# Sliding-window attention layers: half of the heads take their softmax another way, and the next layer's weights arrive in pieces

**Profiler page.** The page is one execution under the profiler, slowest core; times in us unless marked ns, Lnnn a source line. Parts: engine busy times, 40 slices in busy tenths (PEclk is TensorE's granted clock), DMA queues, the critical chain, the costliest instruction groups (busy, mean ns, idle before and its releaser), DMA issues.

```text
span 3961.9 us, 142401 instructions
## 1 busy us (share of the span) xinstructions
PE 3643.4 (92%) x52352; PEld 2871.7 (72%) x52352; DVE 3019.6 (76%) x4585; ACT 3038.1 (77%) x7930; POOL 2579.7 (65%) x3226
## 2 busy tenths in 40 slices
PE   5997999958999999999999999999999999999995
PEld 3775788846777777777777777777777777777774
DVE  6886444447888887887888887888878888788883
ACT  3664666637888888888888888888888888788883
POOL 3554333337777777777777777777777777777771
PEclk9997999979999999999999999999999999999997
DMA  2000000001211112111121111211112111111111
GB/s 93 0 0 4 1 0 0 0 22 25 55 40 33 36 43 56 37 35 37 38 56 39 34 40 37 57 33 40 36 38 59 34 36 39 39 36 38 36 38 42
DMA packets 128657, 134.74 MB, mean 34 GB/s; under 512 B 72001, under 2 KB 81474, under 8 KB 127170
## 3 DMA queue, kind: packets, MB, share of 16 engines
q1 hardware_dynamic: 128066, 126.85, 13.0%
HBM read 24.05 MB, written 2.10 MB: 7 GB/s over the span
## 4 chain that ended last, share of the span: by engine, by line
PE 58%; issue 12%; POOL 7%; DVE 7%; ACT 7%; DMA 4%; SPq 4%; DVEq 0%; ACTq 0%; POOLq 0%
PE bank L1489 6%; PE bank L1808 6%; PE bank L1769 5%; PE bank L1792 5%; PE bank L1491 5%; PE bank L1490 5%; PE bank L1819 4%; DVE tu L1300 3%; PE bank L1640 3%; POOL rsb L635 3%; SPq L480 2%; ACT P L970 2%; POOL P L673 2%; PE bank L1654 2%; PE bank L1677 2%
## 5 line engine op out<-in xcount | busy, mean ns | idle before, releaser
L635 POOL TENSOR_TENSOR rsb<-tu 128x512 f32<-128x512 f32 x768 | 1012.2, 1322 | 188.7 <-DVE tu L1300 125.1
L1300 DVE TENSOR_TENSOR tu<-bank,tabs 128x1024 f32<-128x1024 f32 x768 | 917.9, 1220 | 179.1 <-POOL rsb L635 61.9
L970 ACT ACTIVATE P<-bank,nb,rn 128x64 f32<-128x64 f32 x3072 | 961.8, 454 | 14.3 <-POOL nb L657 14.2
L1489 PE MATMUL bank<-W_high,yTh 128*128 128x512 f32 x1152 | 535.4, 465 | 53.8 <-DVE tu L1300 36.6
L673 POOL TENSOR_TENSOR P<-P,ri 128x1024 f32<-128x1024 f32 x192 | 367.7, 1915 | 297.1 <-DVE ri L1335 294.1
L1769 PE MATMUL bank<-ident,rsb 128*128 128x128 f32 x3072 | 458.5, 280 | 8.2 <-POOL rsb L666 6.6
L1491 PE MATMUL bank<-W_high,yTl 128*128 128x512 f32 x1152 | 458.7, 398 | 0.0
L1490 PE MATMUL bank<-W_low,yTh 128*128 128x512 f32 x1152 | 458.1, 398 | 0.1
L1769 PEld LDWEIGHTS bank<-ident,rsb 128*128 128x128 f32 x3072 | 352.8, 142 | 109.7 <-issue 56.4
L666 POOL TENSOR_TENSOR rsb<-rsb,rn 128x512 f32<-128x512 f32 x384 | 401.5, 1051 | 14.1 <-issue 10.2
L1819 PEld LDWEIGHTS bank<-W,OT 128*128 128x128 f32 x3072 | 371.2, 192 | 21.4 <-issue 2.4
(11 more groups left out here) (160 smaller groups left out, 8039.5 us busy)
## 6 DMA issues: line engine op xcount, KB each, us to landing
QP<-PTs SPq DMA_DIRECT2D x672, 64.0 KB, 2.0
V<-PTs SPq DMA_DIRECT2D x672, 64.0 KB, 2.0
W<-attn_w_dram SPq DMA_DIRECT2D x5, 1536.0 KB, 7.3
xs<-XB SPq DMA_DIRECT2D x48, 128.0 KB
xs<-XB SPq DMA_DIRECT2D x48, 127.0 KB
W<-attn_w_dram SPq DMA_DIRECT2D x5, 512.0 KB, 4.0
F<-up_w_dram SPq DMA_DIRECT2D x6, 384.0 KB, 7.5
XA<-x_dram SPq DMA_DIRECT2D x4, 512.0 KB, 6.1
```

The source lines that it names most:

```text
L635: pool.tensor_tensor(r, t[:, 0], t[:, 1, :, ::-1, :], ALU.add).then_inc(C.rsum.sem, 1)
L970: e = act.activation(pv[:, h], SPS[r][:, c * 2 * WIN:(c + 1) * 2 * WIN].rearrange("t (b k) -> t b k", b=2), ACT.Exp, bias=nb[:, r * 8 + c: ...
L1300: dve.tensor_tensor(t, ps, tb, ALU.mult).then_inc(C.rotated.sem, 1)
L1489: pe.matmul(out, a_high, b_high, start=True, stop=False)
```

**Starting point.**

| what | value |
|---|---|
| time, median of 3 runs | 3957.8 us (3950.27 to 3960.21) |
| the profiled execution's own time | 3963.7 us |
| its span | 3961.9 us |
| TensorE busy, of the span | 3643.4 us (92%) |
| VectorE, ScalarE, GpSimd busy | 3019.6, 3038.1, 2579.7 us |
| the six layers | from about 900 us to the end |
| idle of TensorE with a releaser, 930 to 3900 us | 155.6 us in all |
| ScalarE copy of 128x512, mean of one (2000 to 2500 us) | 641 ns |

**Computes.**

```python
for i in range(6):
    x = attn_layer(shift_tokens(x), Wqkv[i], q_scale[i], k_scale[i], Wo[i]) + x
    x = ffn_layer(shift_tokens(x), ln_g[i], ln_b[i], W1[i], b1[i], W2[i], b2[i]) + x

# attn_layer: 16 heads of 64, windows of 32 that also see the 32 keys before them
q = l2norm(q) * qs;  k = l2norm(k) * ksc          # then both are rotated by position
sim  = einsum('bhwie,bhwje->bhwij', bq, bk2) * 8.0
sim  = where(mask, -max, sim)
attn = softmax(sim, -1)                            # row maximum taken off first
out  = einsum('bhwij,bhwje->bhwie', attn, bv2)
return out @ Wo
# ffn_layer: layer norm, two products to 341 columns, gelu gate, one product back
```

**Change tried.** Three things. For heads 8 to 15 (chunk 1 of the queries) GpSimd now divides out the query's length too; VectorE subtracts the row maximum from their scores while it writes them to the probability tile (`below`, twice a unit), and one plain `Exp` over 512 columns finishes them (`exps_rest`). Heads 0 to 7 keep eight `Exp` with scale and bias. Every engine has a new list of steps. The weights for the next layer are fetched as six pieces of 512 columns in groups 2 to 7 and the feed-forward's as two pieces in groups 4 and 6; the output weight is loaded one place later in the queue, behind the last unit's `spread`.

```diff
                 def exps_heads(w, r):
                     act.wait_ge(C.bias.sem, C.bias.of(n, r + 1))
+                    act.wait_ge(C.below.sem, C.below.of(n, r + 1))
-                    for c in range(8):
+                    for c in range(4):
...
+                def exps_rest(w):
+                    n, p = w.n, w.p
+                    act.wait_ge(C.below.sem, C.below.of(n, 2))
+                    pv = PL[p].rearrange("t (b k) -> t b k", b=2)[:, :, 8 * WIN:16 * WIN]
+                    act.activation(pv, pv, ACT.Exp).then_inc(C.prob.sem, 1)
...
+                def below(w, r):
+                    n, p = w.n, w.p
+                    dve.wait_ge(C.rowmax.sem, C.rowmax.of(n, r + 1))
+                    pv = PL[p].rearrange("t (b c r k) -> t c r b k", b=2, c=8, r=2)[:, 4:8, r]
+                    dve.tensor_tensor(pv, SPS[r][:, BANK // 2:BANK].rearrange("t (c b k) -> t c b k", c=4, b=2),
+                                      mx[:, r * 8 + 4:(r + 1) * 8].unsqueeze(2).unsqueeze(3).to_broadcast([T, 4, 2, WIN]),
+                                      ALU.add).then_inc(C.below.sem, 1)
...
                 # GpSimd's list of steps, new in each group of four units (u = -1, 0, 1 and -2)
+                    t.unit(unit_length, 0, 1)
...
                 # TensorE, transpose_qk
-                    if i >= 2:
-                        pe.wait_ge(C.normed.sem, C.normed.of(n, i - 1))
+                    if i:
+                        pe.wait_ge(C.normed.sem, C.normed.of(n, i))
...
                 # TensorE, scores
+                    pe.wait_ge(C.below.sem, C.below.before(n, 2))
                     pe.wait_ge(C.prob.sem, C.prob.before(n, 2))
...
             def turns(t):
+                t.unit(spread, -4)
+                t.refill_up(load_wo, 1)
                 t.block(shift_state, -2)
                 t.unit(spread, -3)
                 t.unit(spread, -2)
                 t.unit(spread, -1)
-                t.unit(spread, 0)
-                t.refill(load_wo)
...
-                sp.dma_start(W[:, 0:QKV], attn_w[bass.ds(l + 1, 1), :, 0:QKV]...)
-                sp.dma_start(F1[:, :], up_w[bass.ds(l + 1, 1)]...)
+            def next_weights(l, g):
+                if g == 2:
+                    sp.wait_ge(attnw_split, l * QKV_CHUNKS + QKV_CHUNKS)
+                a = (g - 2) * BANK
+                sp.dma_start(W[:, a:a + BANK], attn_w[bass.ds(l + 1, 1), :, a:a + BANK]...)
+                if g == 4:
+                    sp.wait_ge(ffnw_split, l + 1)
+                if g in (4, 6):
+                    a = (g - 4) // 2 * FFP
+                    sp.dma_start(F1[:, a:a + FFP], up_w[bass.ds(l + 1, 1), :, a:a + FFP]...)
```

More of the change, by code:

```diff
@@ L419, in all_layers @@
                 turns(Group(0, None, g, "entry"))
-                if between and g == 2:
-                    between(0)
+                if between and g >= 2:
+                    between(0, g)
             def later(layer, before):
@@ L425, in later @@
                     turns(Group(layer, before, g, "layer"))
-                    if between and g == 2:
-                        between(layer)
+                    if between and g >= 2 and not (isinstance(layer, int) and layer == LAYERS - 1):
+                        between(layer, g)
             with nc.Fori(0, LAYERS - 2 if between else LAYERS - 1, engines=[eng.engine], hint_back_edge=True) as i:
@@ L508, in turns @@
                 t.unit(spread, -1)
-                t.unit(spread, 0)
-                t.refill(load_wo)
[L512 to L520, removed]
+            def next_weights(l, g):
+                if g == 2:
+                    sp.wait_ge(attnw_split, l * QKV_CHUNKS + QKV_CHUNKS)
+                    hold(sp)
+                a = (g - 2) * BANK
+                sp.dma_start(W[:, a:a + BANK], attn_w[bass.ds(l + 1, 1), :, a:a + BANK].rearrange("o p n -> p (o n)"))\
+                  .then_inc(attnw_in, 16)
+                if g == 4:
+                    sp.wait_ge(ffnw_split, l + 1)
+                    hold(sp)
+                if g in (4, 6):
+                    a = (g - 4) // 2 * FFP
+                    sp.dma_start(F1[:, a:a + FFP], up_w[bass.ds(l + 1, 1), :, a:a + FFP].rearrange("o p n -> p (o n)"))\
+                      .then_inc(ffnw_in, 16)
             sp.wait_ge(probs_zero, 1)
@@ L645, in newton @@
                     pool.wait_ge(C.newton.sem, C.newton.of(n, 3))
-                    pool.wait_ge(C.prob.sem, C.prob.before(n, 2, 2))
+                    pool.wait_ge(C.prob.sem, C.prob.before(n, 3, 2))
                     a = slice(w.p * 2 * H, (w.p + 1) * 2 * H)
@@ L709, in turns @@
                 def turns(t):
+                    t.unit(bias, -3, 0)
+                    t.unit(rotate_sum, -2, 3)
+                    t.unit(stage, 0)
+                    t.unit(newton, -2)
+                    t.unit(bias, -3, 1)
+                    t.unit(unit_length, -2, 1)
+                    t.unit(rotate_sum, -1, 0)
                     t.unit(unit_length, -2, 2)
-                    t.unit(stage, 0)
+                    t.refill(split_low, 0)
+                    t.unit(rotate_sum, -1, 1)
@@ L733, in turns @@
[L733 to L748, removed]
+                    t.unit(newton, -1)
+                    t.refill(split_low, 2)
+                    t.refill(split_low, 3)
+                    t.unit(unit_length, -1, 1)
+                    t.unit(rotate_sum, -1, 3)
+                    t.unit(bias, -2, 0)
+                    t.unit(bias, -2, 1)
+                    t.unit(unit_length, -1, 2)
@@ new lines, in turns @@
+                    t.unit(rotate_sum, 0, 0)
+                    t.unit(unit_length, -1, 3)
+                    t.block(split_xnT, -3)
+                    t.unit(rotate_sum, 0, 1)
+                    t.unit(normalise, -2)
+                    t.unit(rotate_sum, 0, 2)
+                    t.unit(rotate_sum, 0, 3)
+                    t.unit(newton, 0)
+                    t.unit(stage, 2)
+                    t.unit(unit_length, 0, 1)
+                    t.refill(split_low, 4)
+                    t.unit(bias, -1, 0)
@@ L749, in turns @@
+                    t.unit(unit_length, 0, 2)
+                    t.unit(rotate_sum, 1, 0)
+                    t.unit(rotate_sum, 1, 1)
+                    t.refill(split_low, 5)
+                    t.unit(bias, -1, 1)
+                    t.unit(rotate_sum, 1, 2)
+                    t.unit(unit_length, 0, 3)
+                    t.unit(stage, 3)
+                    t.unit(rotate_sum, 1, 3)
+                    t.block(make_rstd, -2)
                     t.unit(normalise, -1)
                     t.unit(newton, 1)
+                    t.unit(unit_length, 1, 1)
@@ L1019, in turns @@
                 def turns(t):
+                    t.unit(store_v, -3, 1)
+                    t.unit(square, -1, 0)
                     t.refill(split_high, 0)
+                    t.block(store_xnT, -3)
+                    t.unit(square, -1, 1)
+                    t.unit(exps_heads, -3, 0)
                     t.refill(split_high, 1)
+                    t.unit(exps_heads, -3, 1)
+                    t.unit(exps_rest, -3)
+                    t.unit(store_trans, -2, 0)
+                    t.unit(store_trans, -2, 1)
+                    t.unit(square, -1, 2)
+                    t.unit(square, -1, 3)
                     t.refill(split_high, 2)
-                    t.unit(square, -1, 3)
-                    t.unit(exps_heads, -3, 1)
+                    t.unit(store_trans, -2, 2)
                     t.refill(split_high, 3)
-                    t.unit(store_trans, -2, 2)
                     t.unit(store_o, -4, 0)
                     t.unit(store_trans, -2, 3)
-                    t.unit(store_trans, -1, 0)
+                    t.unit(evac_x, 0)
                     t.unit(root, -1)
-                    t.unit(evac_x, 0)
                     t.unit(store_v, -2, 0)
                     t.unit(store_v, -2, 1)
+                    t.unit(store_trans, -1, 0)
                     t.unit(store_o, -4, 1)
@@ L1037, in turns @@
                     t.unit(exps_heads, -2, 0)
+                    t.unit(exps_heads, -2, 1)
+                    t.unit(square, 0, 2)
+                    t.unit(store_trans, -1, 1)
+                    t.unit(exps_rest, -2)
+                    t.unit(store_o, -3, 0)
+                    t.unit(square, 0, 3)
+                    t.unit(store_trans, -1, 2)
+                    t.unit(store_trans, -1, 3)
+                    t.unit(store_v, -1, 0)
+                    t.unit(evac_x, 1)
+                    t.refill(split_high, 4)
+                    t.unit(store_o, -3, 1)
+                    t.unit(store_trans, 0, 0)
+                    t.unit(root, 0)
+                    t.unit(store_v, -1, 1)
+                    t.refill(split_high, 5)
+                    t.unit(square, 1, 0)
+                    t.unit(square, 1, 1)
+                    t.unit(exps_heads, -1, 0)
+                    t.unit(store_trans, 0, 1)
```

(143 more changed lines are left out.)

92 lines of the change are left out of this document (30 added, 62 removed).

**Predicted.** TensorE was taken as the bound, busy 475 of 500 us. From 3958 us, 55 us (score banks, weight transfers) and 20 us (rotation) came off and 35 us of new waits were added: 3918 us, range 3865 to 3980 us.

**Outcome.** The changed kernel takes 3851.0 us (3850.0 to 3853.9, four runs) against 3959.0 us for the kernel before, run beside it. The profiled execution of the changed kernel has a span of 3849.9 us.

A forecast was written before the change was run, and what follows sets the result against it.

The forecast's parts named there:

- no instruction of TensorE comes or goes: On TensorE: the change gives it no instruction and takes none away, so only its idle time can shrink.
- the added work fits: Off the path: loads become about 360 us ScalarE, 435 us VectorE, 405 us GpSimd of 500, all under TensorE's.
- the relief of ScalarE: Off the path: half of 158.6 us of small exponentials goes, 32 wide ones come, about 59 us less per 32 units.
- the ceiling: TensorE's waits between 930 and 3900 us: only these 155.6 us, about 4% of the kernel, can shrink.
- the four rows of waits that the forecast named: TensorE's waits at score products (36.9 us), behind the gate (13.1 us), the spread's DMAs (19.4 us) and the rotation (62.8 us).
- the early release of the score banks: Before the score products: banks let go by four exponentials, not eight, take most of 36.9 us; part of some 55 us.
- the weights in pieces: Smaller weight transfers take most of 13.1 us behind the gate, half of 19.4 us behind the spread's DMAs; within some 55 us.
- the rotation: TensorE's waits behind VectorE's rotation: the new lists may take 20 us from 62.8 us.
- The doubling: Strongest opposing case: late VectorE and GpSimd double rotation waits, +63 us, the 55 us half gained: about 3990 us; slower given 0.23.
- the new waits: Set against the gain: 35 us from less slack on VectorE and GpSimd and a longer way from scores to probabilities.

**Why the prediction was right in direction and wrong in size and mechanism.**

The cause of the 108 us is that ScalarE's exponentials take 3.2 us a unit instead of 5.0 us, under lists of steps that are laid out for that; neither does it alone. The new lists with the old softmax took 4010.1 us, the new softmax in the old lists 4048.7 us, both slower than the 3957 us of the kernel before, and both together take 3851.0 us, where 3918 us were forecast. With six small exponentials a unit added to the changed kernel, and nothing else changed but 1.5 KB of spare memory a partition, it took 4072.0 us.

Right: that no instruction of TensorE comes or goes; that the added work fits, with VectorE the next tightest. In 500 us VectorE was forecast at 435 us and measured at 447.6 us, GpSimd 405 and 414.0 us, ScalarE 360 and 384.3 us, in a kernel that does 3.7% more work in that time.

Wrong, the step that failed: the relief of ScalarE was counted as off the path, because ScalarE was busy only 419 us of 500. It fed the path, through the copies that TensorE waits for and the squares that VectorE waits for. Under the new lists each added microsecond of exponentials a unit cost TensorE: 0.6 us more took 40 us, 2.2 us more took 221 us, a third to a half of the added time. A share of 84% busy says that there is slack in sum, not that a copy of ScalarE is ready when TensorE comes to it. With the time put back, TensorE waited 45.6 us behind the stores of the transposed queries and VectorE 155.1 us behind the squares; the changed kernel has none of the first and 19.7 us of the second.

Wrong, the ceiling: only idle time was to shrink, and all gain was to come out of 155.6 us of listed waits of TensorE. The listed waits fell to 115 us, 40 us less. That this is the size forecast is luck: the four rows of waits that the forecast named fell by 102 us, where it took off 75 us, and the others rose by 62 us, where it added 35 us. And the matmuls' busy time fell too, by 67 us (3643.4 to 3576.6 us), with the same number of matmuls: stops shorter than a matmul's record lie inside what the profile calls busy, and they became fewer. The weight loads, in contrast, followed the work: busy 1998 us of 2660 in the middle of the layers (75%) before and 2072 us (78%) after, up 3.7% as the matmuls are (3.8%), where the matmuls' own busy time rose only 1.3%. The Trainium skill, in "Perfetto Trace Analysis", section "Identifying the Most-Contended Engine", says that matmul busy time is a poor measure of how close a kernel is to its limit because matmuls are pipelined, and asks for the share of the weight loads, and for the arithmetic done against the peak, instead; this trace agrees: matmul busy time rose by 1.3% where 3.8% more matmuls went through.

Wrong, the early release of the score banks: 36.9 us of waits at the score products were read as waits for the banks, and most were to go when four exponentials instead of eight let a bank go. TensorE did not wait for the banks in the kernel before: a unit's scores never began less than 1.3 us behind the exponentials that free them, and all of the 36.9 us lie behind the first 68 of a unit's 128 products, where nothing is waited for. They fell to 16.0 us for another reason, which stays open. In line with that, a wait until all of a unit's exponentials were done, added to the kernel with eight small exponentials in place of the wide one, changed its time from 3890.6 to 3887.7 us.

Mis-sized, the weights in pieces: put down with the banks for about 55 us. Alone in the kernel before they gave 12 us (18 by the ratio), and with the weights whole again the changed kernel took 3849.5 us, no more than with pieces. They were to halve 19.4 us of waits behind the DMAs that lay out the probabilities of every second unit. Of these, 6.1 us stand in the last layer, which fetches no weights, and with the pieces alone 17.3 us were left. In the changed kernel this row is 3.6 us with pieces and 5.4 us with whole weights, so the pieces are not what moved it; the same wait at the units between rose from 10.4 to 35.7 us.

Mis-sized, the rotation: TensorE's waits behind VectorE's rotation were to fall by 20 us, or to double if VectorE and GpSimd came late. They fell by 52 us, from 62.8 to 10.6 us. The doubling describes another kernel: with the new softmax in the old lists they were 119.7 us. Mis-sized too, the new waits, 35 us by the forecast and 62 us by the rows: 25 us more behind the DMAs that lay out the probabilities of the units between, 15 us with no releaser shown before projections, and 14 us behind GpSimd's multiplication, as it now stands ahead of one more transpose.

That the direction came out right is luck in part: the term that carried the gain, ScalarE's time, was put off the path and so at nothing.

Open: which of the many moves in the lists matter, and whether the old lists could bear the split with GpSimd's added step at another place. The later place of the output weight was never run by itself.

**What to carry to other kernels.**

When fixed lists order four engines that are all 65% busy or more, work taken off an engine that isn't the bound can pay, here only after the lists were laid out anew; time both halves of such a change separately before dropping either, since here each alone cost 1.3% and 2.2% and together they gave 2.7%. For the room left in a TensorE-bound kernel read the weight loads' busy share beside the matmuls', not the list of waits alone. Before a wait is put down to a buffer, look in the trace at whether the buffer was still held when the wait began: here it was free 1.3 us or more before. To learn whether an engine feeds the path, add a known dose of harmless work to it, and read from the trace how large the dose turned out.

**What the hardware showed that was not expected.**

An exponential over 64 columns took 0.32 us of ScalarE with a scale and bias from memory and its input in a score bank, and 0.16 us with constants and its input in the probability tile (84.3 us for 264 and 42.5 us for 263, in one kernel and stretch). The two differ in both respects, so which of them makes the difference was not separated. The same work as one instruction of 512 columns took 0.66 us where eight small ones took 1.3 us: of the 2.55 us that eight took in the old form, dropping scale, bias and bank saved 1.26 us, about half, and making it wide another 0.63 us, a quarter.
